# First layer: one-hots turned a slot further ahead, by products of their upper 16-bit halves

## The chip, the cores and the metric

The kernel runs on one core of a Trainium2 chip. The metric is device time in microseconds (us): the median of three runs is 1531.0 (1529.82 to 1535.05). One further execution was profiled; it took 1530.83 us.

Engines: PE (TensorE, with PEld for its weight loads), DVE (VectorE), ACT (ScalarE), POOL (GpSimd) and SP (SyncE). Each works through its own instructions in program order, and they wait for each other on semaphores.

## The reference

3125 nodes with 256 features; 53125 edges, sorted by destination (`dst`). Two graph layers, each with a layer norm, a relu and a residual. The first is an attention with 4 heads of 64:

```
h = relu(layernorm(x))
q, k, v = h @ Wq.T + bq, h @ Wk.T + bk, h @ Wv.T + bv
e = sum over a head of q[src] * k[dst], times 1/8
m = segment_max(e, dst);  ex = exp(e - m[dst])
rst = segment_sum(ex * v[src], dst) / segment_sum(ex, dst)
```

Then come a gated skip, a norm and a PReLU. The second layer averages weighted neighbour rows and multiplies by a matrix. All inputs and outputs are fp32. The change touches only the edge loop of the first layer, from `e` to the sums.

## The kernel before

**Tiles and steps.** The 3125 nodes make 25 tiles of 128. The edges are cut into 440 steps of up to 128 edges, so that all edges of a step end in one node tile. Four steps (`Q`) are a group, and the program spends one slot of its loop on each group (110 groups, `GR`). Five groups, 20 steps, are a chunk (`PER`, `U`), 22 in all. The running maximum of the scores is found chunk by chunk.

**What a step needs.** POOL gathers 128 rows of q and v from HBM by an indirect DMA (line 734) into a ring of 36 steps. It may gather step r once the sum of step r - 36 is done. DVE builds a one-hot matrix (line 960): edge by node, 1.0 where the edge ends in that node, else 0.0, in fp32; four steps at once, in a ring of 10 groups.

- `turn_hot(g)` (line 836): PE turns the four one-hots of a group into one PSUM bank, `hot_bank`, by transposes, and waits for the copy of the group before.
- `copy_hot(g)` (line 752): ACT copies the bank into `hotT`, which has two buffers, and waits until spread_k of group g - 2 is done.
- `spread_k(g, m)` (line 854): PE multiplies `hotT` with the node tile's k, two steps a half m, into one of three banks. So each edge gets the k of its node.
- `multiply`, `reduce` (lines 969, 976): DVE multiplies with the gathered q and sums within each head. That is the score.
- `scale_v` (line 795): ACT multiplies v with exp(score - maximum), four instructions a step, 16 a group.
- `sum_v(g, u)` (line 868): PE multiplies the one-hot, unturned, with the scaled rows: the sums by node, in one of three banks.
- `add_sum` (line 1050): DVE adds them to the tile's accumulator.

**Order.** The order is written out by hand, one loop per engine. In slot g, PE and DVE make scores of group g and sums of group v = g - 7 (`LAG`); ACT scales group g - 6. PE's slot before the change: sum 0, (turn_rows), sum 1, turn_hot(g+1), (carry_back), sum 2, spread_k(g+1, 0), (turn_scores), sum 3, spread_k(g+1, 1). Those in brackets are there in some slots only.

**The chunk's maximum.** In the last slot of a chunk, DVE masks the scores (line 983), PE transposes them (`turn_scores`, line 883), and DVE scans them forward and back (`scan_on` line 989, `scan_back` line 995). In the first slot of the next chunk PE turns the ends of the scans into a row (`turn_rows`, lines 888 to 894), DVE scans that row (`scan_rows`, line 1000), and PE spreads the result to all edges (`carry_back`, lines 899 and 900, which waits for the row scan and for line 1003). DVE takes the maximum of three parts (lines 1003, 1008, 1012), subtracts it from the scores (`shift_scores`, line 1018), and ACT makes the exponentials (line 777). Later the open node's sums are scaled down (`fade_open`, line 1032). Once a chunk, PE and DVE each load 20 tile numbers into registers (`load_node_tiles`, line 644); PE does so ahead of spread_k of the next chunk.

## Time and profile before

| | |
|---|---|
| median of 3 runs | 1531.0 us |
| the profiled execution | 1530.83 us, span 1528.9 us |
| busy over the span | PE 1227.8 us (80%), DVE 1064.1 (70%), ACT 887.4 (58%), POOL 836.7 (55%) |
| first layer's loop | gathers start at 104.9 us; one-hots are turned from 107.6 to 802.1 us |
| mean granted TensorE clock | 0.925 of 2.4 GHz |

A row of the profile that groups instructions gives the line, the engine, what is written and read, the count, the union of their times in us, the mean length in ns, and the idle time of the engine just ahead of them with what ended it. "remote" and "issue" are ends of waits that the profile ties to no instruction. A fp32 matmul stands there as two records, a transpose as one. The records' ends on PE are modelled, and neighbours overlap, so pitches are read from starts.

### The profile page before, as it was taken

The page shows a single profiled execution, that of the slowest core. Times are in us where ns is not written, and L with a number is a line of the kernel's source. Part 1 is how long each engine was busy: PE and PEld are TensorE (multiplying, and loading weights), DVE is VectorE, ACT ScalarE, POOL GpSimd, SP SyncE. Part 2 cuts the span into 40 slices and gives each one's busy share as a digit, 9 for nine tenths or more (in the row PEclk, how much of TensorE's full clock was granted, in tenths as well). Part 3 has the DMA queues.
Part 4 walks back from the last instruction along what each step waited for, and adds up shares of the span by engine and source line. Part 5 has one row for each costly group of instructions (what it writes and reads, how often), then busy time and mean ns, then how long its engine had stood idle before and what let it go on. Part 6 is the DMA issues. An engine that isn't in the chain of part 4 may idle for free. (4 is left out here: it accounts for less than half of the span.)

```text
span 1528.9 us, 22240 instructions
## 1 busy us (share of the span) xinstructions
PE 1227.8 (80%) x5219; PEld 910.8 (60%) x5219; DVE 1064.1 (70%) x2575; ACT 887.4 (58%) x2613; POOL 836.7 (55%) x864
## 2 busy tenths in 40 slices
PE   6875888887888787878888786498888879788886
PEld 5663565666666566666664464376666657566653
DVE  5761687888778787887887894366666666666666
ACT  2121586787778776877785473355555556555530
POOL 3017176666666665666660205466666666666660
PEclk9987899899999999999999887699999999999989
DMA  6137166666666666666663013233333333333332
GB/s 181 64 129 212 26 183 172 168 185 183 177 163 182 181 176 164 181 183 183 175 184 116 0 42 119 69 92 97 90 95 95 91 95 97 92 95 96 92 105 88
DMA packets 78766, 195.69 MB, mean 128 GB/s; under 512 B 15690, under 2 KB 34546, under 8 KB 78644
## 3 DMA queue, kind: packets, MB, share of 16 engines
q0 software_dynamic: 54000, 169.58, 40.1%
q1 hardware_dynamic: 21134, 21.50, 4.4%
q10 hardware_dynamic: 3510, 3.20, 0.6%
q8 instruction: 50, 0.82, 0.2%
q14 instruction: 72, 0.59, 0.1%
HBM read 180.98 MB, written 13.24 MB: 127 GB/s over the span
## 5 line engine op out<-in xcount | busy, mean ns | idle before, releaser
L734 POOL DMA_INDIRECT ring<-qv_tab,v_src x440 | 439.3, 998 | 336.7 <-PE bank L868 146.5
L1468 POOL DMA_INDIRECT y_ring<-y_tab,e_idx x381 | 372.6, 978 | 272.2 <-issue 94.1
L795 ACT ACTIVATE ring<-ring 128x65 f32<-128x65 f32 x1720 | 431.8, 337 | 0.0
L1617 DVE SCALAR_TENSOR_TENSOR kx<-bank,rdeg,kx 128x256 f32 x440 | 212.6, 483 | 223.8 <-PE bank L1567 148.4
L1567 PE MATMUL bank<-y_ring,hot 128*128 x880 | 266.2, 418 | 111.9 <-DVE hot L1578 74.1
L854 PE MATMUL bank<-kx,hotT 128*128 x880 | 250.2, 411 | 83.7 <-issue 51.0
L868 PE MATMUL bank<-ring,hot 128*128 128x265 f32 x880 | 272.0, 409 | 14.3 <-issue 9.1
L1548 PE MATMUL bank<-y_parts,src_hot 128*128 128x512 f32 x875 | 277.3, 449 | 1.3 <-ACT src_hot L1503 1.0
L1502 ACT ACTIVATE src_hot<-src_off,piece_id 128x640 fp32r<-128x640 f32 x175 | 144.6, 826 | 228.6 <-PE bank L1548 91.2
L1567 PEld LDWEIGHTS bank<-y_ring,hot 128*128 128x128 f32 x880 | 164.6, 201 | 186.3 <-issue 159.7
L854 PEld LDWEIGHTS bank<-kx,hotT 128*128 128x128 f32 x880 | 170.7, 202 | 143.0 <-issue 117.9
L1050 DVE TENSOR_TENSOR acc<-acc,bank 128x265 f32 x440 | 185.6, 422 | 55.0 <-PE bank L868 40.7
L1548 PEld LDWEIGHTS bank<-y_parts,src_hot 128*128 128x128 f32 x875 | 172.5, 198 | 39.8 <-ACT src_hot L1503 5.1
L969 DVE TENSOR_TENSOR ring<-ring,bank 128x512 f32<-128x512 f32 x220 | 148.3, 680 | 56.9 <-remote 40.6
L868 PEld LDWEIGHTS bank<-ring,hot 128*128 128x128 f32 x880 | 156.1, 197 | 50.7 <-ACT ring L795 14.6
L752 ACT COPY hotT<-bank 128x512 f32<-128x512 f32 x110 | 63.9, 581 | 163.7 <-PE bank L836 113.0
L1578 DVE TENSOR_SCALAR hot<-iota_f,v_loc,v_wgt 128x128 f32<-128x128 f32 x440 | 152.9, 350 | 1.2 <-issue 1.2
L1503 ACT ACTIVATE src_hot<-src_hot,ones 128x640 fp32r<-128x640 f32 x175 | 145.2, 830 | 5.7
L976 DVE TENSOR_REDUCE score<-ring 128x16 f32<-128x1024 f32 x110 | 133.4, 1213 | 0.8
L960 DVE TENSOR_TENSOR hot<-iota_f,v_loc 128x512 f32<-128x512 f32 x110 | 75.1, 683 | 0.0
L836 PE MATMUL bank<-ident,hot 128*128 128x128 f32 x440 | 67.4, 277 | 6.6 <-DVE hot L960 6.6
L836 PEld LDWEIGHTS bank<-ident,hot 128*128 128x128 f32 x440 | 56.0, 143 | 19.6 <-DVE hot L960 6.9
(269 smaller groups left out, 988.8 us busy)
## 6 DMA issues: line engine op xcount, KB each, us to landing
ring<-qv_tab,v_src POOLq DMA_INDIRECT x440
qv_tab<-qv_out SPq DMA_DIRECT2D x25, 264.0 KB, 2.0
y_ring<-y_tab,e_idx POOLq DMA_INDIRECT x381
y_tab<-acc SPq DMA_DIRECT2D x12, 256.0 KB, 2.6
out_dram<-kx ACTq DMA_DIRECT2D x24, 128.0 KB
xs<-in_x_dram SPq DMA_DIRECT2D x4, 640.0 KB, 12.6
kx<-in_x_dram SPq DMA_DIRECT2D x4, 640.0 KB
src_i<-in_src_dram SPq DMA_DIRECT2D x35, 64.0 KB
```

The source lines that it names most:

```text
L734: pool.indirect_dma_start(one_step(r, 0, PITCH), None, qv_tab, bass.IndirectOffsetOnAxis(ap=v_src[:, r:r + 1], axis=0)).then_inc(got[r % R ...
L795: A.activation(part, part, ACT.Copy, scale=one_step(r, EX + h, EX + h + 1)).then_inc(scaled, 1)
L854: mm = T_.matmul(spread_bank[n % 3][:, (u % 2) * D:(u % 2 + 1) * D], hotT[:, g % 2, u, :], kx[:, bass.ds(tiles[(g * Q + u) % U], 1), :], s ...
L868: T_.matmul(sum_bank[r % 3][:, 0:DEG + 1], hot_of(r), one_step(r, D, D + DEG + 1), start=True, stop=True).then_inc(sums_done, 1)
L969: V.tensor_tensor(qs, qs, spread_bank[n % 3][:, :].rearrange("p (u d) -> p u d", u=2), ALU.mult).then_inc(qk_used, 1)
L1050: V.tensor_tensor(a, a, sum_bank[r % 3][:, 0:DEG + 1], ALU.add).then_inc(sums_added, 1)
L1468: pool.indirect_dma_start(y_ring[:, e % RH, :], None, y_tab, bass.IndirectOffsetOnAxis(ap=e_idx[:, e:e + 1], axis=0)).then_inc(y_got[e % R ...
L1503: A.activation(src_hot[:, n % SRCS, :, :], src_hot[:, n % SRCS, :, :], ACT.Relu, bias=ones[:, 0:1], scale=-1.0).then_inc(src_hot_ready, 1)
L1548: last = T_.matmul(pick_bank(k)[:, 0:2 * D], src_hot[:, n % SRCS, j, :], y_parts[:, T, :], start=(T == 0), stop=(T == NT - 1))
L1567: T_.matmul(bank[r % SB][:, 0:D], hot[:, r % HR, :], y_ring[:, bass.ds(places[r % LOADED], 1), :], start=True, stop=True).then_inc(sums_do ...
L1578: V.tensor_scalar(hot[:, r % HR, :], iota_f[:, 0:P], v_loc[:, r:r + 1], v_wgt[:, r:r + 1], ALU.is_equal, ALU.mult).then_inc(hot_ready, 1)
L1617: V.scalar_tensor_tensor(row, bank[r % SB][:, 0:D], rdeg[:, bass.ds(tiles[r % U], 1)], row, ALU.mult, ALU.add).then_inc(sums_added, 1)
```

## The change

The one-hots of two groups are turned ahead of the loop instead of one, and of three are built instead of two. In slot g, PE turns g + 2 and ACT copies it, after three of its four scalings; DVE builds g + 3 at the slot's end. The transposes become matmuls of bf16: the upper 16 bits of an fp32 1.0 or 0.0 are the bf16 1.0 or 0.0, so `upper_halves` reads every second half-word of the one-hot and of the identity. The product is the same matrix. PE's slot becomes: sum 0, (turn_rows), sum 1, spread_k(g+1, 0), sum 2, (carry_back), turn_hot(g+2), (turn_scores), spread_k(g+1, 1), sum 3. DVE's row scan and the three parts of the maximum come later in its slot.

```diff
+        def upper_halves(t):
+
+            return t.bitcast(BF16)[:, 1::2]
...
                 act.wait_ge(tables_set, 1)
                 copy_hot(0)
+                copy_hot(1)
                 for g in range(GR + LAG - 1):
...
                         scale_v(v, 0)
-                        if v % PER > 0:
-                            scale_v(v, 1)
-                    if g + 1 < GR:
-                        copy_hot(g + 1)
-                    if v >= 0:
-                        if v % PER == 0:
-                            scale_v(v, 1)
-                            if v > 0:
-                                fade_of(v // PER)
+                        scale_v(v, 1)
+                        if v % PER == 0 and v > 0:
+                            fade_of(v // PER)
                         if v < SHARED:
                             scale_v(v, 2)
-                        if v < SHARED:
-                            scale_v(v, 3)
...
+                    if g + 2 < GR:
+                        copy_hot(g + 2)
+                    if 0 <= v < SHARED:
+                        scale_v(v, 3)
...
-                        last = T_.transpose(hot_bank[:, u * P:(u + 1) * P], hot_of(g * Q + u), ident[:, :])
+                        last = T_.matmul(hot_bank[:, u * P:(u + 1) * P], upper_halves(hot_of(g * Q + u)), upper_halves(ident[:, :]), start=True, stop=True)
...
                 turn_hot(0)
+                turn_hot(1)
...
                         sum_v(v, 1)
-                    if g + 1 < GR:
-                        turn_hot(g + 1)
-                    if chunk_begins:
-                        carry_back(g // PER - 1)
-                    if v >= 0:
-                        sum_v(v, 2)
...
                         spread_k(g + 1, 0, tiles)
+                    if v >= 0:
+                        sum_v(v, 2)
+                    if chunk_begins:
+                        carry_back(g // PER - 1)
+                    if g + 2 < GR:
+                        turn_hot(g + 2)
                     if chunk_ends:
                         turn_scores(g // PER)
+                    if g + 1 < GR:
+                        spread_k(g + 1, 1, tiles)
                     if v >= 0:
                         sum_v(v, 3)
-                    if g + 1 < GR:
-                        spread_k(g + 1, 1, tiles)
...
                 build(1)
+                build(2)
...
                     if chunk_ends:
...
-                        if g + 2 < GR:
-                            build(g + 2)
                         scan_on(g // PER)
...
                             add_sum(v, 3, tiles)
+                        if g + 3 < GR:
+                            build(g + 3)
                         continue
                     if g < GR:
                         multiply(g, 0)
+                    if v >= 0:
+                        add_sum(v, 0, tiles)
+                    if g < GR:
+                        multiply(g, 1)
                     if chunk_begins:
                         scan_rows(g // PER - 1)
                         top_of_both(g // PER - 1)
                     if v >= 0:
-                        add_sum(v, 0, tiles)
+                        add_sum(v, 1, tiles)
+                        add_sum(v, 2, tiles)
                     if g < GR:
-                        multiply(g, 1)
-                    if v >= 0:
-                        add_sum(v, 1, tiles)
+                        reduce(g)
                     if chunk_begins:
                         top_of_from(g // PER - 1)
-                    if g + 2 < GR:
-                        build(g + 2)
-                    if chunk_begins:
                         top_of_to(g // PER - 1)
-                    if v >= 0:
-                        add_sum(v, 2, tiles)
-                    if chunk_begins:
                         shift_scores(g // PER - 1)
-                    if g < GR:
-                        reduce(g)
...
                     if v >= 0:
                         add_sum(v, 3, tiles)
+                    if g + 3 < GR:
+                        build(g + 3)
```

## Rows read from the trace of the kernel before

**Rows 1.** 200 to 780 us: PE, PEld, DVE, ACT, POOL busy; clock; DMA share, GB/s.
```profile
200.00:780.00 580.00, 478.54 (x2253) 360.64 (x2251) 465.44 (x982) 441.65 (x1797) 377.47 (x378) 0.96 0.65 177
```
**Rows 2.** One line's instructions: ns min/median/max, first and last start; line 883.
```profile
L883 PE MATMUL bank<-ident,masked_s x22: 272/306/436, 174.0 to 809.4; 128*80 128x128 f32 x22
```
**Rows 3.** Groups by line, 200 to 780 us: busy us, mean ns, idle before.
```profile
L734 POOL DMA_INDIRECT ring<-qv_tab,v_src x378 | 378.2, 1000 | 202.6 <-PE bank L868 108.5 <-issue 71.3 <-remote 22.8
...
L854 PE MATMUL bank<-kx,hotT 128*128 x755 | 213.1, 407 | 67.5 <-issue 43.3 <-ACT hotT L752 23.1 <-DVE ring L969 1.0
...
L1050 DVE TENSOR_TENSOR acc<-acc,bank 128x265 f32 x378 | 159.3, 421 | 45.0 <-PE bank L868 34.5 <-remote 7.5 <-issue 0.9
...
L969 DVE TENSOR_TENSOR ring<-ring,bank 128x512 f32<-128x512 f32 x190 | 128.1, 680 | 9.2 <-remote 7.9 <-PE bank L854 0.5
...
L976 DVE TENSOR_REDUCE score<-ring 128x16 f32<-128x1024 f32 x94 | 114.0, 1213 | 0.6
...
L960 DVE TENSOR_TENSOR hot<-iota_f,v_loc 128x512 f32<-128x512 f32 x94 | 64.2, 683 | 0.0
...
L752 ACT COPY hotT<-bank 128x512 f32<-128x512 f32 x95 | 55.2, 581 | 126.2 <-PE bank L836 86.8 <-remote 29.2 <-issue 10.1
...
L899 PE MATMUL bank<-passed_on,ones 1*128 1x80 f32 x38 | 9.6, 340 | 17.6 <-DVE top L1003 13.9 <-DVE passed_on L1000 2.3 <-issue 1.4
...
L1000 DVE TENSOR_TENSOR_SCAN passed_on<-row_cuts,bank 1x164 f32<-1x164 f32 x19 | 9.2, 482 | 29.7 <-remote 14.5 <-PE bank L894 12.8 <-issue 2.5
...
L989 DVE TENSOR_TENSOR_SCAN fwd<-cuts,bank 80x128 f32<-80x128 f32 x18 | 7.4, 411 | 7.2 <-PE bank L883 3.9 <-issue 2.1 <-remote 1.0
```
**Rows 4.** Busy us by engine, as rows 1, from turn to turn of one-hots.
```profile
626.40:636.30 9.90, 7.26 (x32) 4.73 (x31) 6.57 (x15) 5.13 (x20) 5.77 (x7) 0.83 0.66 182
636.30:641.20 4.90, 4.90 (x26) 4.04 (x25) 4.83 (x14) 4.02 (x18) 3.23 (x4) 1.00 0.62 166
```
**Rows 5.** Instructions in order of time: start us, length us, [idle before <-releaser].
```profile
626.10 0.60 PE L836 MATMUL bank<-ident,hot 128*128 128x128 f32 x4
...
626.63 0.69 PE L868 MATMUL bank<-ring,hot 128*128 128x265 f32 x2
...
626.72 0.96 POOL L734 DMA_INDIRECT ring<-qv_tab,v_src  x1 [0.30 <-issue]
...
628.81 0.69 DVE L969 TENSOR_TENSOR ring<-ring,bank 128x512 f32<-128x512 f32 x1 [1.73 <-remote]
628.95 0.59 ACT L752 COPY hotT<-bank 128x512 f32<-128x512 f32 x1 [1.85 <-remote]
...
629.43 3.94 ACT L795 ACTIVATE ring<-ring 128x65 f32<-128x65 f32 x16
...
629.68 1.34 PE L854 MATMUL bank<-kx,hotT 128*128 x4 [2.36 <-issue]
...
639.08 0.64 ACT L777 ACTIVATE ring<-diff 128x16 f32<-128x16 f32 x5
...
639.99 1.06 PE L868 MATMUL bank<-ring,hot 128*128 128x265 f32 x4
...
651.61 0.69 PE L868 MATMUL bank<-ring,hot 128*128 128x265 f32 x2
...
653.07 0.59 ACT L752 COPY hotT<-bank 128x512 f32<-128x512 f32 x1 [1.60 <-PE bank L836]
```
**Rows 6.** Line 644, the load of the tile numbers, both sequencers.
```profile
L644 DVEq TENSOR_LOAD <-t_int x44: 1347/1351/2057, 105.8 to 1508.1; - x44
L644 PEldq TENSOR_LOAD <-t_int x22: 1357/1360/1548, 106.0 to 777.5; - x22
```
**Rows 7.** Weight loads and products of line 836, and a bf16 weight load, line 844.
```profile
L836 PEld LDWEIGHTS bank<-ident,hot x440: 139/141/230, 107.6 to 802.0; 128*128 128x128 f32 x147
L836 PE MATMUL bank<-ident,hot x440: 272/273/445, 107.6 to 802.1; 128*128 128x128 f32 x147
...
L844 PEld LDWEIGHTS bank<-bias_parts,ones_b x16: 90/90/98, 115.4 to 172.8; 3*128 3x128 bf16 x16
```

## The prediction

> **What bounds the kernel now.** I read the busy row of a long steady stretch of the first layer first, then its pace, then the idle time by line, then single slots in order of time.
>
> In the stretch from 200 to 780 us no engine is full: PE is busy 478.5 of 580 us, DVE 465.4, ACT 441.7, POOL 377.5, at a granted clock of 0.96 [rows 1]. The layer has 110 slots in 22 chunks of five. The score transpose of line 883 comes once a chunk, from 174.0 to 809.4 us, 21 chunks apart: 30.3 us a chunk [rows 2]. The stretch holds 95 copies of line 752 [rows 3], so 95 slots or 19 chunks, at 6.11 and 30.5 us.
>
> The idle time by line [rows 3] tells who stands still. PE stands 67.5 us ahead of line 854 (spread_k, which needs the copied one-hots) and 17.6 us ahead of line 899 (carry_back), 85 of its 101.5 us. ACT stands 126.2 us ahead of line 752, the copy of the turned one-hots. So one loop is bare in every slot: PE turns the one-hots of slot g+1, ACT copies them out of the single bank, and PE spreads k with them, two to four instructions later. DVE stands 45.0 us ahead of its sums (line 1050), 29.7 ahead of the row scan (1000), 7.2 ahead of the score scan (989).
>
> From one turn of one-hots to the next, the slot from a chunk's end into the next chunk takes 9.90 us here, PE busy for 7.26 of it; the slot behind it takes 4.90, PE busy throughout [rows 4]. In order of time the long slot begins with four transposes and two records of a sum product on PE, over at 627.32; DVE and ACT, both waiting for PE, go on only at 628.81 and 628.95, and PE itself stands 2.36 us ahead of line 854. From 651.61 to 652.30 the same is seen again: ACT goes on at 653.07 [rows 5]. PE's results thus reach the others 0.8 to 1.6 us late at times, and the copy stands right in that gap. Part of the 2.36 us is PE's load of 20 tile numbers, 1.36 us once a chunk [rows 6]. DVE has such a load too, 1.35 us [rows 6]. This bounds the first layer: waits along a chain, with three engines not far below the pace. The second layer is not touched.
>
> **The change part by part.** Sums are made against the profiled run: 1530.83 us, a span of 1528.9 and 1.9 around it. The median of the timed runs, 1531.0, is the same time.
>
> 1. *Turning a slot further ahead.* PE turns the one-hots of g+2 where it turned those of g+1, and ACT copies them after three of its four scalings. spread_k(g+1, 0) then needs a copy made in the slot before. The slack is some 0.6 of a slot, 3 us, against a late signal of 1.6 and a copy of 0.58 [rows 3, 5]. So the 67.5 us go, except the load: 19 x 1.36 = 25.8 stay. Gone: 41.7 us. The number of buffers (one bank, two copies) is the same, and the copy's guard (spread_k of the slot g) is met a slot earlier. Should the cover fail, spread_k waits as today. What ACT has queued behind a waiting copy is the scaling of the fourth step (16 instructions in 3.94 us [rows 5], so about 1 us), a chunk's small copies, and then the next slot's scalings; their sums are due on PE a slot later.
>
> 2. *carry_back after spread_k and sum 2.* Records of line 868 follow each other by (1.06 - 0.41)/3 = 0.22 us, and I take the same for line 854, with the same length of 0.41; those of line 836 by 0.11 [rows 3, 5, 7]; a sum product is two records, a spread_k four, a turn four. PE comes to carry_back one spread_k (0.87) and one sum (0.44) later and one turn (0.44) earlier: 0.9 us later. But DVE makes the row scan later too, after one sum and one multiply more, 0.42 + 0.68 = 1.1 us [rows 3]. The two nearly cancel for PE; for DVE the 29.7 us ahead of the scan shrink, since 1.1 x 19 = 21 us of work now lie in them. I count PE's 17.6 us as gone because the scan no longer stands idle for turn_rows but runs when reached; both ends are kept: 0 and 17.6.
>
> 3. *Products of upper halves in place of transposes.* Four transposes take 0.60 us [rows 5], 0.273 of it the last [rows 7], so they start 109 ns apart. Their weight load takes 141 ns and overlaps. No row shows a bf16 product of this kind. From above: today's 109 ns, nothing saved (an fp32 read covers the same bytes as one of every second half-word), or a loss if the 141 ns of the weight load no longer overlap, 32 ns x 4 x 95 = 12 us in the stretch; from below: 90 ns, a bf16 load of 128 columns with three rows only [rows 7]. I take 95, near that row: 14 ns x 4 x 95 = 5.3 us in the stretch, 0.06 us a slot.
> The weight load as the row shows it: 141 ns for the fp32 one-hots, 90 for bf16. The Trainium skill (TensorE: Matmul & The Clock Gate, section "Weight-path perf modes") says that 128 weights that are not fp32 load by a fast path, measured at about twice the speed; by that an estimate of 70 ns a load would make it about 16 us of PE work saved in the stretch in place of 5. The trace shows 1.6 times on another shape, so it agrees in kind; the sum goes by the row.
>
> 4. *DVE's order.* build goes to the end of the slot, where its guard (all sums of g-7) has just been met by the fourth sum; it costs nothing new. Ahead of line 989 it no longer covers the score transpose: 0.68 us less cover where 7.2/19 = 0.4 us is idle now, so up to 0.68 us a chunk lost there, and at least 0. The shift comes one reduce later and one build earlier, 1.21 - 0.68 = 0.5 us; ACT's exponentials wait for it, and ACT has a slot and a half until their sums are due. Nothing on the path.
>
> 5. *Start.* One more turn (0.60) and one more build (0.68) come ahead of the first spreads [rows 3, 5]: 1.3 us lost, once.
>
> Sum for PE in the stretch: 41.7 + 17.6 + 5.3 = 64.6 us, 3.4 a chunk: 30.5 becomes 27.1. What is late next: floors per chunk are PE 478.5/19 = 25.2 + 1.36 - 0.3 = 26.3; DVE 24.5 + 1.35 = 25.9; POOL 20 gathers of 1.00 + 0.30 between them [rows 3, 5] = 26.0; ACT 23.2. None forbids 27.1, but three stand within 1.2 us of it, and late signals still hit DVE and POOL, which have no slack of a slot: 1.6 and 0.8 us in this chunk, part of which today's waits already hold. I add 1.1: 28.2 a chunk, a saving of 2.3. Over 21 chunks 48 us, less 1.3: 47. 1530.8 - 47 = **1484**.
>
> **Rivals.**
>
> A. *The late signals stay and take the place of the wait.* If half of the 59.3 us ahead of lines 854 and 899 is lateness of PE that shows again ahead of the sums on DVE and the gathers on POOL, 1.5 us a chunk comes back, 0.3 of it already in the 1.1 above: a saving of (2.3 - 1.2) x 21 = 23, **1508**. For it: DVE and ACT restart within 0.14 us of each other, long after the records that they wait for [rows 5]. Against it: a slot of 4.90 us right behind [rows 4].
>
> B. *All floors reached*: 26.3 a chunk, 4.2 x 21 = 88 less 1.3, **1444**; halfway is 1464. For it: an ordinary slot at 4.90 already. Against: in-order engines with three sum banks never meet all floors.
>
> C. *The wait moves to ScalarE.* At a chunk's start the copy now stands behind five exponentials (0.64) and twelve scalings (3.0) [rows 5], which wait for a later shift. If it comes late in that slot alone, up to 1 us a chunk returns: 21 us, **1505**. Against it: ACT begins the exponentials at 639.08 with no idle time ahead of them, and its 16 scalings of a slot take 3.94 us of 6.11 [rows 5]. The Trainium skill (same page, section "Architectural detail") calls ScalarE a strict first-in, first-out queue, which is what gives this rival its mechanism; the trace agrees, all of ACT's rows stand in program order.
>
> D. *Slower: the chunk's own chain is longer.* Its place is the passage from mask to shift. If this chain and not the copy sets the long slot of 9.90 us, nothing is gained at line 854, DVE loses 0.68 ahead of line 989, and PE stands 0.3 longer at line 899 with the turn, a spread and a sum behind it: 0.94 x 21 = 20 us, **1551**. It decides once the gain at the copy is under 0.94 us a chunk. For it: the long slot is the one far off 5 us [rows 4]. Against: its largest idle piece on PE is the 2.36 us ahead of line 854.
>
> E. *No change*: gain and loss of A and D balance, 1531.
>
> **Numbers.** About 0.3% (4.6 us) is what can be told from no change. Forecast (1465 to 1503) 0.52; A 0.16; C 0.08; B 0.12; E 0.04; D 0.08. Faster 0.88, same 0.04, slower 0.08. The range leaves out B's far end, and D with E: 1454 to 1522.
>
> **What would show it.** Right: idle ahead of line 854 about 26 to 35 us in 580, ACT's idle ahead of line 752 well under 126, chunks of 28.2 us between score transposes, POOL busy over 0.69 of the stretch. Step 3: the four products under 0.55 us. Wrong: the same idle sum ahead of lines 868 and 1050 (A); ahead of 989, 1000 or 899 over 3 us a chunk (D); ahead of 854 by line 752 at chunk starts (C).

## The result and the profile after

The changed kernel takes 1518.4 us (median of 10 runs, 1516.3 to 1521.5); the kernel before took 1535.5 in the 10 runs beside it. The ratio is 0.989, 95% interval 0.986 to 0.991: 17 us or 1.1% faster. The forecast was 1484, with faster at 0.88. The sign came and the range holds the time, but of the forecast 47 us little more than a third came. The profiled run took 1517.7 us, a span of 1515.7. An execution can fall into a slower state of the chip; all times and ratios here are taken over the fast executions.

The busy row of the changed kernel for the stretch of [rows 1], with the same columns:
```profile
200.00:780.00 580.00, 465.08 (x2316) 338.29 (x2316) 487.14 (x1011) 449.01 (x1838) 375.84 (x389) 0.99 0.67 182
```
Its groups by line in that stretch (busy us, mean ns, idle before). Lines have moved by one to four: 855 is spread_k, 869 the sums, 884 the score transpose, 900 carry_back, 1052 the adding of the sums, 1002 the row scan, 991 the score scan, 756 the copy, 837 the turning:
```profile
L738 POOL DMA_INDIRECT ring<-qv_tab,v_src x389 | 376.9, 969 | 205.3 <-PE bank L869 102.7 <-issue 88.9 <-remote 13.6
L869 PE MATMUL bank<-ring,hot 128*128 128x265 f32 x778 | 225.1, 398 | 22.8 <-DVE acc L1052 8.1 <-ACT ring L799 7.4 <-issue 7.1
L855 PE MATMUL bank<-kx,hotT 128*128 x778 | 212.1, 395 | 50.0 <-issue 38.0 <-DVE ring L971 9.2 <-ACT hotT L756 2.8
L1052 DVE TENSOR_TENSOR acc<-acc,bank 128x265 f32 x388 | 164.6, 424 | 63.9 <-PE bank L869 37.5 <-remote 9.5 <-issue 8.3
...
L756 ACT COPY hotT<-bank 128x512 f32<-128x512 f32 x97 | 55.8, 575 | 125.7 <-remote 74.2 <-PE bank L837 43.3 <-issue 8.2
L837 PE MATMUL bank<-ident,hot 128*128 128x128 bf16 x388 | 39.1, 222 | 0.0
...
L900 PE MATMUL bank<-passed_on,ones 1*128 1x80 f32 x40 | 9.8, 331 | 10.6 <-issue 5.0 <-DVE top L1005 4.8 <-DVE passed_on L1002 0.8
...
L1002 DVE TENSOR_TENSOR_SCAN passed_on<-row_cuts,bank 1x164 f32<-1x164 f32 x20 | 9.5, 476 | 1.5 <-remote 1.5
...
L991 DVE TENSOR_TENSOR_SCAN fwd<-cuts,bank 80x128 f32<-80x128 f32 x19 | 7.9, 417 | 16.2 <-PE bank L884 13.5 <-remote 2.6
...
L884 PE MATMUL bank<-ident,masked_s 128*80 128x128 f32 x19 | 6.0, 314 | 25.8 <-issue 22.4 <-DVE masked_s L985 3.4
```
Two lines of the kernel before, to compare:
```profile
L868 PE MATMUL bank<-ring,hot 128*128 128x265 f32 x758 | 233.0, 406 | 11.7 <-issue 8.9 <-DVE acc L1050 2.0 <-ACT ring L795 0.5
...
L883 PE MATMUL bank<-ident,masked_s 128*80 128x128 f32 x18 | 5.7, 319 | 1.3 <-DVE masked_s L983 0.8
```
There are 97 copies in 580 us where there were 95: 5.98 us a slot, 29.9 a chunk after 30.5 [rows 1, 3]. The old waits have shrunk: spread_k's wait for the copy is 2.8 us where it was 23.1, the row scan's idle time went from 29.7 to 1.5, carry_back's from 17.6 to 10.6 [rows 3]. But others have grown: 25.8 us ahead of the score transpose (1.3 before), 22.8 ahead of the sums (11.7), 63.9 ahead of DVE's adds (45.0), 16.2 ahead of the score scan (7.2). And ACT still stands 125.7 us ahead of its copy, as before (126.2), although PE hardly waits for that copy any more.

One chunk end of the changed kernel in order of time (start us, length us, idle before):
```profile
611.95 0.96 POOL L738 DMA_INDIRECT ring<-qv_tab,v_src  x1 [0.30 <-issue]
611.95 0.40 PE L837 MATMUL bank<-ident,hot 128*128 128x128 bf16 x4
...
613.21 0.95 POOL L738 DMA_INDIRECT ring<-qv_tab,v_src  x1 [0.30 <-issue]
...
613.81 0.31 PE L884 MATMUL bank<-ident,masked_s 128*80 128x128 f32 x1 [1.46 <-issue]
...
615.47 0.58 ACT L756 COPY hotT<-bank 128x512 f32<-128x512 f32 x1 [3.84 <-remote]
615.58 0.42 DVE L991 TENSOR_TENSOR_SCAN fwd<-cuts,bank 80x128 f32<-80x128 f32 x1 [1.32 <-PE bank L884]
615.65 0.96 POOL L738 DMA_INDIRECT ring<-qv_tab,v_src  x1 [1.49 <-PE bank L869]
```
PE has turned the one-hots by 612.35 and the scores by 614.12. ACT and DVE, both idle, take them up at 615.47 and 615.58, 3.1 and 1.5 us late, and POOL goes on in the same moment. POOL's last gather had ended at 614.16. This is the late signal of [rows 5], and it is no shorter than it was: of the copies that ACT began out of idleness between 200 and 700 us, 24 of 62 came over 1 us behind the end of PE's last product in the kernel before, 21 of 51 in this one, up to 4.1 us in both.

Only PE's signals are late. In the kernel before, PE stood idle for ACT's copy 55 times between 200 and 700 us; 53 times spread_k began 0.14 us behind the copy's end, as at 629.68 in [rows 5]. Each time that they are waited for, in both kernels, ACT's exponentials begin 0.03 or 0.04 us behind DVE's shift and PE's score transpose 0.06 us behind DVE's mask. So it is not that ACT, DVE or PE hear late of everything: what leaves PE is late.

### The profile page after: what moved, and what is told of

Same layout as the page of the kernel before. It is cut to its first block and busy times, and to the rows that moved or that the text cites. A ratio compares the mean times of both kernels' runs of the same rounds, so it can differ in the third digit from the quotient of the medians.

```text
span 1515.7 us, 22240 instructions
## 1 busy us (share of the span) xinstructions
PE 1194.0 (79%) x5219; PEld 869.9 (57%) x5219; DVE 1073.7 (71%) x2575; ACT 883.8 (58%) x2613; POOL 824.7 (54%) x864
## 5 line engine op out<-in xcount | busy, mean ns | idle before, releaser
L738 POOL DMA_INDIRECT ring<-qv_tab,v_src x440 | 426.4, 969 | 332.6 <-PE bank L869 140.1
L855 PE MATMUL bank<-kx,hotT 128*128 x880 | 243.3, 400 | 60.2 <-issue 39.5
L869 PE MATMUL bank<-ring,hot 128*128 128x265 f32 x880 | 258.7, 404 | 26.5 <-DVE acc L1052 10.3
L1548 PE MATMUL bank<-y_parts,src_hot 128*128 128x512 f32 x875 | 274.2, 445 | 1.0 <-ACT src_hot L1503 0.8
L855 PEld LDWEIGHTS bank<-kx,hotT 128*128 128x128 f32 x880 | 158.7, 194 | 99.2 <-issue 81.3
L837 PE MATMUL bank<-ident,hot 128*128 128x128 bf16 x440 | 44.9, 224 | 7.4 <-DVE hot L962 6.6
L837 PEld LDWEIGHTS bank<-ident,hot 128*128 128x128 bf16 x440 | 30.6, 99 | 29.1 <-issue 11.0
```

The lines of the kernel that those rows point to most:

```text
L738: pool.indirect_dma_start(one_step(r, 0, PITCH), None, qv_tab, bass.IndirectOffsetOnAxis(ap=v_src[:, r:r + 1], axis=0)).then_inc(got[r % R ...
L855: mm = T_.matmul(spread_bank[n % 3][:, (u % 2) * D:(u % 2 + 1) * D], hotT[:, g % 2, u, :], kx[:, bass.ds(tiles[(g * Q + u) % U], 1), :], s ...
L869: T_.matmul(sum_bank[r % 3][:, 0:DEG + 1], hot_of(r), one_step(r, D, D + DEG + 1), start=True, stop=True).then_inc(sums_done, 1)
L1548: last = T_.matmul(pick_bank(k)[:, 0:2 * D], src_hot[:, n % SRCS, j, :], y_parts[:, T, :], start=(T == 0), stop=(T == NT - 1))
```

## The experiments

The first questions were which part of the change gives the gain, and whether an engine's own work, or the chain from mask to scan, is the new bound. Later ones set theory G (the gathers make PE's signals late, and that sets the pace) against H (the three compute engines wait for each other in a ring). In every time below the kernel before, run beside it, took 1535 to 1536 us. For the last six runs, on two other chips, it took 1560.6 and 1568.4, and that is said there. Where an edit leaves out work, the result is no longer the reference's; such kernels only tell what that work costs.

**The products alone**, on the kernel before:
```diff
-last = T_.transpose(hot_bank[...], hot_of(g * Q + u), ident[:, :])
+last = T_.matmul(hot_bank[...], upper_halves(hot_of(g * Q + u)), upper_halves(ident[:, :]), start=True, stop=True)
```


> Before, with the bf16 products of upper halves alone. The products start 58 ns apart in the trace of after, where the transposes were 109 apart: 0.20 us a slot less on PE, 22 us over 110 slots. PE stands on the bare loop turn, copy, spread in before, so the products lie on it. Theory 1 (after is held by the passage at the chunk's end between DVE and PE, and before by the bare loop): this part alone gives 10 to 20 us. Theory 2 (signals of PE that come late set the pace, whatever PE has to do): under 5 us.

1537.0 us, ratio 0.999 (0.996 to 1.001): nothing. Its busy row and the products in 200 to 780 us:
```profile
200.00:780.00 580.00, 474.88 (x2235) 353.98 (x2233) 462.43 (x975) 436.01 (x1773) 372.42 (x373) 0.93 0.64 174
L840 PE MATMUL bank<-ident,hot 128*128 128x128 bf16 x376 | 37.1, 220 | 0.0
L858 PE MATMUL bank<-kx,hotT 128*128 x748 | 224.8, 428 | 78.0 <-ACT hotT L756 38.6 <-issue 35.7 <-DVE ring L973 3.6
```
The turning fell from 57 to 37 us of PE time, four products in 0.40 us instead of 0.60. The time came back as idle time ahead of spread_k (67.5 to 78.0) and as a lower granted clock (a mean over stretches at 2.4 and at 1.2 GHz), 0.93 after 0.96, at which a spread_k record took 428 ns instead of 407 [rows 3].

**Turning ahead, with fp32 transposes**: the changed kernel with the first line of that diff put back.

> After, but with the fp32 transposes of before: the order alone. Theory 1 (DVE and the passage at the chunk's end set the pace of after; PE has room in the other slots): the transposes cost little there, 1518 to 1523 us. Rival (PE's work is what counts): 0.2 us a slot comes back, about 1538 us, and the order is worth nothing by itself.

1522.2 us, 0.989 (0.985 to 0.993). The gain is that of the whole change; the products have no part in it that can be measured.

**Turning ahead alone**, in the order of before (builds three ahead at the slot's end, fp32):
```diff
 # PE, and ACT's copy_hot alike
-turn_hot(g + 1)
+turn_hot(g + 2)
 # DVE
-build(g + 2)
+build(g + 3)      # behind the fourth sum
```


> Before, with the one-hots turned and copied one slot further ahead and built three ahead at the slot's end; carry_back, the spreads and DVE's scans and maxima stay where they were, transposes in fp32. If the bare loop was what the prediction took it for, this gives most of the order's gain, 10 to 40 us against before. If the wait only moves to the mask and the scans at the chunk's end, under 5 us, and the idle time ahead of lines 883 and 989 (score transpose and scan) grows by what line 854's shrinks.

1528.1 us, 0.994 (0.991 to 0.997). In its groups by line the wait ahead of spread_k is gone, and most of it stands ahead of the turning:
```profile
L855 PE MATMUL bank<-kx,hotT 128*128 x764 | 210.6, 400 | 10.3 <-issue 9.0 <-ACT hotT L752 1.3
...
L837 PE MATMUL bank<-ident,hot 128*128 128x128 f32 x380 | 62.0, 286 | 57.9 <-DVE hot L962 31.0 <-issue 26.7
```
8 us lie between the two expectations, 10 to 40 and under 5. The wait did move, but to the turning, which now waits for DVE's build, and not to the score transpose and the scan. The new places of carry_back and of PE's and DVE's steps seem to bring the other half of the gain; the intervals of this kernel and of the one before it here overlap, so the halves are not measured.

**Light gathers** on the changed kernel: from the 37th on, 128 of 528 columns are fetched, out of another table.
```diff
-pool.indirect_dma_start(one_step(r, 0, PITCH), None, qv_tab, ...)
+pool.indirect_dma_start(one_step(r, 0, PITCH if r < RS else 128), None, qv_tab if r < RS else qv_small, ...)
```


> After, but from step 36 on each gather fetches 128 columns of another table in place of 528 (the rest of a row is stale, so scores and sums are not the reference's); as many gathers and as many waits, a quarter of the bytes. Theory L (PE's signals reach the others 1 to 3 us late because of the gathers' traffic, and that is what holds after): the late restarts vanish, DVE's idle time ahead of its sums falls under 30 us in 580 and the time falls by 30 us or more. Rival (traffic has no part; the order of waits and DVE's work hold it): within 8 us of after.

1520.2 us in a single execution. The DMA share fell from 0.67 to 0.17 and the time stayed, late restarts and all: 22 of 52 copies begun out of idleness between 200 and 700 us come over 1 us late. Theory L, the traffic, falls: three quarters of the bytes less return nothing.

**Less work for one engine**, four times, all on the changed kernel. DVE reduces half of the columns:
```diff
-group(g, 0, D).rearrange("p u (h d) -> p u h d", h=HEADS)
+group(g, 0, D).rearrange("p u (h d) -> p u h d", h=HEADS)[:, :, :, 0:DH // 2]
```


> After, with DVE's reduce over the first 32 of each head's 64 columns (scores are then half sums, not the reference's): 0.6 us less DVE work a slot, 66 us over 110 slots. Theory D (DVE, busy 487 of 580 us plus its loads, is what holds after): 40 us or more less than after. Rival P (DVE waits for PE, PE sets the pace): under 10 us less. Rival Q (the passage at the chunk's end alone, DVE's way from multiply to mask being one leg of it): 22 x 0.6 = 13 us less.

PE sums with one bf16 record in place of two fp32 ones:
```diff
-T_.matmul(sum_bank[...], hot_of(r), one_step(r, D, D + DEG + 1), ...)
+T_.matmul(sum_bank[...], upper_halves(hot_of(r)), upper_halves(one_step(r, D, D + DEG + 1)), ...)
```


> After, with sum_v on the upper halves of one-hots and rows: one bf16 record in place of two fp32 ones, so sums are only those of the rows' upper 16 bits. PE's work falls by about 1.3 us a slot. Theory D (DVE holds after): under 15 us less than after. Rival P (PE's own work, with its results coming late, holds it): 50 us or more less, since results come sooner.

ACT scales two heads of four:
```diff
-for h in range(HEADS):
+for h in range(HEADS // 2):
```


> After, with two of the four heads of v scaled on ACT (the sums of the other two are unscaled): ACT's work falls by 2 us a slot. ACT has been given a slot of lead, so both theories say the same: within 5 us of after. If instead the rival that the copy waits behind ACT's scalings (the prediction's C) holds, 15 us or more less.

And the passage from mask to scan is covered by other work:
```diff
 # PE
+spread_k(g + 1, 1, tiles)
 turn_scores(g // PER)
-spread_k(g + 1, 1, tiles)
 # DVE
+add_sum(v, 2, tiles)
 scan_on(g // PER)
-add_sum(v, 2, tiles)
```


> After, with the passage at the chunk's end covered: PE turns the scores after the second spread_k instead of ahead of it, and DVE adds the sum of step 2 ahead of the scans. In after, PE stands 25.8 us in 580 ahead of the score transpose and DVE 16.2 us ahead of the scan. If the passage sets part of the pace (Rival Q), the first goes to under 8 us and the time falls by 5 to 20 us against after. If DVE's work alone sets it, the waits move and the time stays within 3 us of after.

They took 1523.5, 1523.2, 1519.8 and 1524.5 us. Their busy rows, in that order:
```profile
200.00:780.00 580.00, 477.25 (x2263) 350.67 (x2263) 426.78 (x990) 440.33 (x1804) 370.21 (x381) 0.94 0.66 179
```
```profile
200.00:780.00 580.00, 427.32 (x1919) 274.56 (x1917) 484.35 (x1008) 448.35 (x1835) 374.69 (x386) 0.82 0.66 181
```
```profile
200.00:780.00 580.00, 477.94 (x2294) 350.56 (x2294) 483.02 (x1003) 265.78 (x1057) 369.40 (x385) 0.94 0.66 180
```
```profile
200.00:780.00 580.00, 474.51 (x2297) 338.72 (x2296) 484.96 (x1003) 446.54 (x1824) 380.08 (x385) 0.97 0.66 180
```
60 us less of DVE, 38 less of PE, 183 less of ACT: none bought a microsecond. PE's 38 are fewer than the 126 (1.3 a slot) that the edit was to take: the granted clock fell to 0.82, where a spread_k record took 476 ns instead of 395. No engine's own work is the bound by itself, nor is that passage: the waits moved to the other lines. The one number that no edit moved is POOL's: 369 to 380 us busy.

**No gathers** past the 36th, first on the changed kernel:
```diff
+if r < RS:
     pool.indirect_dma_start(one_step(r, 0, PITCH), None, qv_tab, ...)
```


> The kernel after, whose first layer gathers only its first 36 tiles: from the 37th on nothing is fetched, and every later slot works on what lies in the ring (the output is then not the reference's); the tables, all instructions of PE, DVE and ACT and all their other waits stay. Theory G (the gathers pace the first layer of the changed kernel: they are issued back to back for 5.0 of the 6.0 us of a slot, and ACT, DVE and POOL restart together 1.3 to 3 us after PE's signal while they are under way): the late restarts go, three in a chunk of five slots at about 1.5 us each, so 30 us a chunk become some 25.5 to 27, and with 21 such chunks the kernel takes 1518 - 60 to - 95 = 1425 to 1458 us. Rival H (the pace is set by the order of the three compute engines, each waiting for the next in a ring): within 8 us of the kernel after, 1510 to 1526, with 29.5 to 30 us a chunk, and the late restarts of ACT and DVE stay at the same places.

and the same on the kernel before (in both, the waits for rows to land ask for the first 36 alone):

> The same on the kernel before: its first layer gathers only its first 36 tiles (output not the reference's). Theory G: the late restarts go here too, but the turned one-hot is still late, so what the change was forecast to save appears between this and the kernel after without gathers: this one is 40 to 50 us slower than that. Rival H: 1527 to 1540 us, and the difference of the two without gathers stays near the 17 us that the change gives with them.

1454.0 us (0.948, 0.944 to 0.951) and **1428.8** (0.931, 0.928 to 0.935). These are the two runs that decide. Their busy rows from 200 to 700 us, the changed kernel first:
```profile
200.00:700.00 500.00, 437.45 (x2244) 327.26 (x2242) 468.91 (x977) 436.29 (x1793) 0.00 (x0) 1.00 0.00 1
```
```profile
200.00:700.00 500.00, 465.80 (x2332) 360.54 (x2331) 477.63 (x1020) 452.71 (x1857) 0.00 (x0) 1.00 0.01 1
```
The first holds 94 slots, the second 98:

| us a chunk | with gathers | without | the gathers' cost |
|---|---|---|---|
| before | 30.5 | 25.5 | 5.0 |
| after | 29.9 | 26.6 | 3.3 |

Two expectations met and one missed. The late restarts are gone: in neither kernel does the copy start over 1 us behind PE's end; begun out of idleness, it always starts 0.04 us behind. In the changed kernel without gathers, in order of time:
```profile
576.83 0.41 PE L841 MATMUL bank<-ident,hot 128*128 128x128 bf16 x4
...
577.27 0.59 ACT L760 COPY hotT<-bank 128x512 f32<-128x512 f32 x1 [3.16 <-PE bank L841]
```
The pace rose as theory G said, and H, which had the pace unchanged, falls. How a gather could do this in another way than by late signals: by POOL's own time, or by rows that land late. POOL's 20 gathers of 1.00 us with 0.30 between them take 26.0 us a chunk [rows 3, 5], so 0.5 of the 5.0 in the kernel before is a bound that no prompt signal removes; in the changed kernel they take 25.4, under its 26.6. DVE stands 9.2 us of 580 ahead of its multiply before [rows 3], at most 0.5 a chunk for rows, and 0.7 us of 580 in the changed kernel. What I had expected next, that the forecast 40 to 50 us would now show between the two kernels, came out with the other sign: the kernel before is 25 us faster. Groups by line, 200 to 700 us, of before without gathers:
```profile
L858 PE MATMUL bank<-kx,hotT 128*128 x780 | 207.9, 389 | 34.2 <-ACT hotT L756 34.2
L1054 DVE TENSOR_TENSOR acc<-acc,bank 128x265 f32 x391 | 164.2, 420 | 2.4 <-issue 0.4
```
and of after without gathers:
```profile
L859 PE MATMUL bank<-kx,hotT 128*128 x752 | 201.7, 391 | 35.0 <-issue 17.5 <-DVE ring L975 17.5
L1056 DVE TENSOR_TENSOR acc<-acc,bank 128x265 f32 x376 | 159.7, 425 | 28.1 <-DVE acc L1056 16.2 <-PE bank L873 7.5 <-issue 0.3
...
L888 PE MATMUL bank<-ident,masked_s 128*80 128x128 f32 x18 | 5.5, 308 | 26.2 <-DVE masked_s L989 26.2
```
In before, PE still waits 1.7 us a chunk for the copy, and it can cost little, because DVE is busy 96% of the time. In after DVE has new idle time: 16.2 us where an add waits for the add before it (the second and third sum now stand next to each other), 0.9 us a chunk, and PE waits 1.4 us a chunk for DVE's mask.

**How many gathers, and how large.** Every second one left out, then every one cut to 64 rows, both on the changed kernel:
```diff
+if r < RS or r % 2 == 0:
     pool.indirect_dma_start(...)
```


> The kernel after with every second gather of the first layer left out from the 37th on (output not the reference's). Theory G with a price per gather: half of what no gathers at all gives. Theory G with a threshold (they hurt only when issued back to back): nearly all of it. Rival H: within 8 us of the kernel after.


```diff
-one_step(r, 0, PITCH), ... ap=v_src[:, r:r + 1]
+one_step(r, 0, PITCH)[0:P // 2, :], ... ap=v_src[0:P // 2, r:r + 1]    # from the 37th on
```


> The kernel after with every gather from the 37th on, each for 64 rows instead of 128 (output not the reference's). If the number of rows (one descriptor each) makes the price, this gives as much as every second gather left out; if it is the number of gather instructions, nothing, within 5 us of the kernel after; rival H: nothing in both.

1451.3 us and 1518.8. Half of the gathers are as good as none; half of the rows in each is worth nothing. POOL's line in the two:
```profile
L742 POOL DMA_INDIRECT ring<-qv_tab,v_src x189 | 191.6, 1014 | 311.1 <-PE bank L873 271.1 <-issue 40.0
```
```profile
L738 POOL DMA_INDIRECT ring<-qv_tab,v_src x331 | 307.8, 930 | 193.8 <-PE bank L869 113.1 <-issue 73.2 <-remote 7.4
```
A gather of 64 rows takes POOL 930 ns and one of 128 rows 969, so halving the rows leaves POOL's runs as they were. So it is the issue of gathers that hurts, not what they carry.

**Where POOL pauses.** In the trace of the changed kernel most gathers come in runs of four to seven without a gap over 0.30 us (64 of 75 runs between 200 and 700 us), and most of PE's held signals land 1.0 to 1.5 us after a run's last gather. In the kernel before, 43 of 94 runs are that long, and 9 of the 24 copies that come over 1 us late start while POOL is already in its next gather. Theory T took the first trace literally; its rival N says that the number of gathers in a slot alone costs, wherever the pauses lie. First a wait that ends a run early, ahead of the third gather of a slot (before) or the fourth (after):
```diff
 pool.wait_ge(sums_done, r - RS + 1)
+if r % Q == 2:
+    pool.wait_ge(hot_turned, min(GR, (r - RS) // Q + LAG + 2))
```


> The kernel before, whose POOL waits, ahead of the third of the four gathers that a slot sets free, also for PE's signal that this slot's one-hot is turned; nothing else. Theory T (while gathers run back to back PE's signals are held, and they land 1.0 to 1.3 us after POOL has paused; without any gather the kernel takes 1429 us): a run of gathers can then no longer be long when the turned one-hot is due, its copy on ACT starts at most about 1.3 us late instead of up to 4.1, and of the 5.0 us that the gathers cost a chunk 1 to 3 go: 1470 to 1510 us. Rival N (it is the number of gathers in a slot alone that costs, wherever the pauses lie): no gain, and the added waits push gathers later: 1530 to 1560 us.

> The same on the kernel after: the wait stands ahead of the fourth gather, for the one-hot that this slot turns. Theory T: 1470 to 1505 us. Rival N: 1512 to 1545 us.

Beside a kernel before of 1560.6 us they took 1554.0 (0.996, 0.987 to 1.004) and 1542.3 (0.982, 0.976 to 0.989, where the changed kernel had 0.989). The expected 1470 to 1510 and 1470 to 1505 missed: the wait gave nothing that can be told from noise. But it did not make what was to be tried either: in the first, 27 runs are still of five gathers and more (38 before), and copies still come over 1 us late, up to 3.6 us in the first and 4.2 in the second. These two runs speak neither for T nor against it.

Then one gather of four left out, and the four gathers of a slot in one run behind its fourth sum, both on the changed kernel:
```diff
+if r < RS or r % Q != 3:
     pool.indirect_dma_start(...)
```


> The kernel after with one gather of every four of the first layer left out from the 37th on (output not the reference's). With all gathers it takes 1518 us, with half of them 1451, with none 1454. A price per gather (about 64 us for 18 gathers in each of 21 chunks) would put this kernel near 1500 us or, if half of the gathers is where the price begins, at 1485. If only back-to-back gathers cost (POOL then has 3.8 us of gathers in a slot of 5.3 to 6, and a pause in each): 1450 to 1470.


```diff
-if r >= RS:
-    pool.wait_ge(sums_done, r - RS + 1)
+if r >= RS and r % Q == 0:
+    pool.wait_ge(sums_done, r - RS + Q)
```


> The kernel after, whose POOL waits once for all four sums of a slot and then issues its four gathers in one run, instead of one gather behind each sum: the same gathers, one pause in each slot, always at the same place. Theory T (PE's signals are held during a run and land 1.0 to 1.3 us after it): the time moves with the place of the pause, by 10 us or more in one direction; a signal that falls early in the run is then late by up to 4 us in every slot, so I expect slower, 1530 to 1560. Rival N (the number of gathers alone): within 8 us of 1518.

Beside a kernel before of 1568.4 us: **1464.6** (0.936, 0.927 to 0.944) and **1571.3** (1.003, 0.999 to 1.007). The first ends its first layer at 760.2 us. The changed kernel, on other chips, does so at 820.5 with all gathers and at 756.4 with none. So there is no even price per gather: nearly all of it goes with the fourth. The same gathers in another rhythm cost the whole gain: it takes as long as the kernel before. Their line for the copy (three gathers of four first):
```profile
L760 ACT COPY hotT<-bank 128x512 f32<-128x512 f32 x93 | 53.1, 571 | 66.1 <-issue 42.4 <-remote 17.5 <-PE bank L841 6.1
```
```profile
L756 ACT COPY hotT<-bank 128x512 f32<-128x512 f32 x78 | 45.0, 577 | 137.1 <-remote 90.7 <-PE bank L837 44.4 <-issue 2.0
```
In the second, 31 of 47 copies begun out of idleness come over 1 us late, up to 4.7. With three gathers of four 18 of 42 still do, in a kernel that hardly suffers by it; with every second gather left out none does. Two more lines tell what the times hang on. DVE's adds with three gathers of four, and DVE's multiply with the four in one run:
```profile
L1056 DVE TENSOR_TENSOR acc<-acc,bank 128x265 f32 x374 | 158.6, 424 | 29.3 <-DVE acc L1056 12.4 <-PE bank L873 6.6 <-remote 4.2
```
```profile
L971 DVE TENSOR_TENSOR ring<-ring,bank 128x512 f32<-128x512 f32 x155 | 105.3, 681 | 22.4 <-DMA ring<-qv_tab,v_src 16.5 <-issue 5.4
```
The late copies of the first have a slot of slack. Ahead of the adds, which have none, DVE stands 29.3 us of 500, as good as the 28.1 without gathers, where the changed kernel has 56.1 in the same stretch. In the second, DVE also waits for rows that land late, 22.4 us of 500, because each slot's first three gathers are now issued later. So this run does not part a different pause from later gathers, and it shows no more than that the rhythm of the same gathers counts. Neither N nor T is shown: what is left open is why the fourth gather matters so much.

**Which part of the change costs the 25 us** that show without gathers: the builds and turning further ahead (B), or the new places in PE's and DVE's order (P). The kernel that turns ahead alone, and the one with the covered passage, both without gathers past the 36th:

> The kernel that turns and copies the one-hots one slot further ahead in the order of before (fp32 transposes, builds at the slot's end), and gathers only its first 36 tiles (output not the reference's). Between the kernels before and after, both without gathers, lie 25 us in favour of before. Theory B (the builds at the slot's end and one slot further ahead cost it: PE then waits for DVE's build or mask): this one too is 10 to 30 us slower than before without gathers, 1439 to 1460 us. Theory P (the new places in PE's and DVE's order cost it: the second spread of keys ahead of the fourth sum, the reduce and the shift moved): it is as fast as before without gathers or faster, 1410 to 1432 us.

> The kernel after without gathers past the 36th tile (output not the reference's), and with the turning of the scores behind the second spread of keys on PE, the third sum's add ahead of the scans on DVE. After without gathers waits 26.2 us of 500 ahead of the turning of the scores, for DVE's mask: 1.4 us a chunk. Theory P: if this wait is what puts it 25 us behind before without gathers, moving it under the spread gives 1.0 to 1.4 us a chunk, 21 to 29 us: 1425 to 1433. If the wait only moves to the scans: 1448 to 1460.

1449.9 and 1461.5 us, the first within B's range, the second beyond P's 1425 to 1433. These ran on a chip with a slower kernel before, so the end of the first layer is the fairer measure (the last add of a sum, from the span's start): before 733.6, turning ahead alone 746.9, after 756.4, covered 755.9. 13.3 of the 22.8 us lost come with turning and building a slot further ahead (theory B), where PE waits 27.8 us of 500 for DVE's build:
```profile
L841 PE MATMUL bank<-ident,hot 128*128 128x128 f32 x384 | 61.9, 284 | 27.8 <-DVE hot L966 27.8
```
The other 9.5 come with the rest of the change, the new order above all (theory P). Covering the wait ahead of the score transpose returned nothing: there it fell from 26.2 to 9.6 us of 500, and ahead of carry_back it rose from 1.2 to 9.3.

## Why the prediction was wrong in size

The account, by subtraction: of each chunk the order of before needs 25.5 us and the gathers add 5.0; the order of after needs 26.6 and the gathers add 3.3. Over 21 chunks the change loses 23 us by its order and gains 36 of what the gathers cost, which are late signals for the most part. That leaves 13, and the two profiled runs are 13.2 us apart. The last add of the first layer agrees: 836.1 us before, 820.5 after, 733.6 and 756.4 without gathers.

*What bounds the kernel.* The prediction read the loop turn, copy, spread as bare because PE stands 67.5 us ahead of line 854 [rows 3]. Without late signals the same wait was still there, 34.2 us of 500, in a kernel 107 us faster. The reading "waits along a chain" was right; that the longest idle time names the link to cut was not.

*Step 1, the turning ahead.* The copy's wait did go (23.1 to 2.8 us), but the 41.7 us did not become time: idle time ahead of the line fell from 67.5 to 50.0, not to 25.8, and 25.8 us turned up ahead of the score transpose. This is the failed step. It took the wait ahead of spread_k for the cost of a bare loop, and counted all of it but the load as gone. Without gathers, turning ahead and the rest of the change save nothing: the pace goes from 25.5 to 26.6. What the change gains, 1.7 us a chunk, is cost of the gathers that it escapes, PE's late signals above all, and the prediction had that lateness wrong twice. It took 1.6 and 0.8 us from the end of the sum product. But the copy waits for the turning, over at 626.70 [rows 5] and at 651.64:
```profile
651.04 0.60 PE L836 MATMUL bank<-ident,hot 128*128 128x128 f32 x4
```
That makes 2.2 and 1.4 us. And it gave PE's other signals, to the scans and the adds, too little: they are late by the same cause and have no slot of slack. In the sum all that was the term "I add 1.1"; all that the gathers cost the changed kernel measures 3.3 a chunk. The 2.2 between are 46 us over 21 chunks, 0.5 a chunk of them made good by the rest: 26.6 and 3.3 are 29.9, where 27.1 and 1.1 were 28.2. That PE's part of the sum, 27.1 a chunk, lies near the 26.6 of the changed kernel without gathers is luck: PE is busy for 23.3 of them, at a granted clock of 1.00, and idle for 3.3, where the sum had it busy for 24.9 and idle for 2.2.

*Step 2, carry_back.* DVE's wait went as worked out (29.7 to 1.5). PE's fell by 7.0 of the 17.6 counted; both ends had been kept.

*Step 3, the products.* The four take 0.40 us, under the 0.55 named, and start 58 ns apart, beyond the lower end of 90: 19 us of PE's time in the stretch in place of 5.3. The weight load takes 99 ns where the fp32 one takes 141 [rows 7], 1.4 times as fast. The estimate of 16 us (by 39 ns a product it comes to 15) drawn from the Trainium skill (TensorE: Matmul & The Clock Gate, section "Weight-path perf modes") was nearer on PE's time, though its twofold load did not show. None of it reached the kernel's time, as the run with the products alone shows.

*Step 4, DVE's order, costed at nothing.* It was not free: 0.9 us a chunk of DVE's idle time without gathers stands between two adds put next to each other, and the score scan's wait grew from 7.2 to 16.2 us, 0.45 a chunk, within the bound of 0.68. With gathers the gap between the two adds is there too, 0.21 us each time; whether it costs time there, among the waits for late signals, no run shows.

*Step 5, the start,* was not measured by itself; the eleventh copy starts at 192.0 us, where it started at 197.3 before.

*The floors.* DVE's was put at 25.9 from DVE's busy time plus its load of tile numbers. The kernel before without gathers runs at 25.5, DVE busy 96%: such a bound is near, and 25.9 was put a little too high for it. POOL's floor of 26.0 counted the gathers for the time that they take POOL; what they cost the other engines was not in it.

*The rivals.* A was the right one in kind: late signals took the place of the wait, ahead of DVE's adds and PE's sums. Its 1508 halved the idle time of PE to get its size, and the result lies 10 us beyond it. D forecast a loss of 0.94 us a chunk, and without gathers the change does lose 1.1. But the size met by luck: at D's places, the score scan and carry_back, stand 0.0 and 1.2 us of 500, and the loss stands at the mask and between two adds, and at the build in the kernel that turns ahead alone. Of the signs of being right only that of step 3 came: 50.0 us ahead of spread_k (26 to 35 named), 125.7 ahead of the copy ("well under 126"), 29.9 us a chunk (28.2), POOL busy 0.65 of the stretch (over 0.69). The sign of A came: the idle time ahead of the sums and of DVE's adds grew by 30 us. D's did not: ahead of the scans and carry_back stand 28.3 us, 1.5 a chunk, where over 3 were named.

**What stays open.** Why PE's signals wait while gathers are issued back to back, when DVE's and ACT's do not; why one gather of four makes nearly all of the price; and where the pauses would have to lie. No kernel that computes the whole result beat the changed one beyond noise here.

## What to carry to other kernels

When ACT, DVE and POOL restart within 0.2 us of each other, well behind the record that each waits for, don't treat the waits one by one. Look for what holds all the signals of that engine, and try it by leaving that traffic out: here one run without gathers told more than four edits that took work from the engines. Do the same to the kernel before, since a wait that lasts longest in a disturbed kernel may cost nothing in an undisturbed one. And a buffer or an order with more slack between engines is worth what it hides of such lateness, less what it adds to the order itself: 1.7 less 1.1 us a chunk here.

## What the hardware showed unexpectedly

- PE's signals land up to 4.1 us late while POOL issues indirect gathers in runs with 0.30 us between them, and 0.04 us behind the record without gathers. With 64 rows in place of 128, or a quarter of the columns, nothing changes; with one gather of four left out the first layer ends at 760.2 us in place of 820.5.
- The signals of DVE and ACT stay prompt in the same stretches: 0.03 us from DVE's shift to ACT's exponentials, 0.06 from its mask to PE's transpose, 0.14 from ACT's copy to PE's spread_k.
- The same program differs by chip: the kernel before took 1535 to 1536 us on some, and 1560.6 and 1568.4 on two others. The first layer without gathers did not: it ended at 755.9 us in the covered kernel on one of the two, and at 756.4 in the changed kernel on another chip.
- Products of bf16 halves, read with a stride of two out of fp32 tiles, start 58 ns apart; fp32 transposes start 109 ns apart.
- With less work for PE its granted clock was lower: 0.96 to 0.93 with the products alone, 0.99 to 0.82 with the sums in one record. Without gathers it was 1.00. Each is a mean over stretches at 2.4 GHz and at 1.2; a record of spread_k took 407 ns at 0.96 and 428 at 0.93.
- Two adds on DVE, one behind the other into the same accumulator, stand 0.21 us apart in 74 of 76 cases without gathers; in the kernel before, where other work lies between them, no add between 200 and 700 us waits so for the add before it.
